# Graph layer with experts: flags of the general path moved behind the head statistics, matrix of the rows' own term built within the first loop steps

## The edit

VectorE computes the flags behind the head statistics, no longer ahead of them. The sums over rows are collected in `ps3`, not in `ps2`, whose banks the first loop steps use. `kv` is built for both halves at once, by four functions that VectorE runs at the ends of the loop's steps -1, 0, 1 and 2. Only the first scatter of TensorE (it writes `ps3`), ScalarE's fifth clearing of `agg` and the queue that loads rows for the mix still wait for `kv`; ScalarE waits for the last use of the heads ahead of the loop instead.

```diff
--- before.py
+++ after.py
@@ -155,7 +155,8 @@
         rep = sb(compose, "rep", [M, 2, 128])
         compose.close()
         sq = sb(early, "sq", [P, JB * H, HC])
-        kv_tmp = sb(early, "kv_tmp", [128, 3, 128])
+        kv_tmp = sb(early, "kv_tmp", [128, 2, 2, 128])
+        kv_wt = sb(early, "kv_wt", [128, 2, 2, 128])
         sum_diag = sb(early, "sum_diag", [128, 2, 128])
         pick = sb(early, "pick", [128, 2, M, 3])
         pick_m = sb(early, "pick_m", [128, 2, 3])
@@ -163,7 +164,7 @@
         kb_col = sb(early, "kb_col", [128, 2])
         vw_bc = sb(early, "vw_bc", [128, D])
         vb_bc = sb(early, "vb_bc", [128, D])
-        kv_col = sb(early, "kv_col", [128, 2])
+        kv_col = sb(early, "kv_col", [128, 2, 2])
         head_block = sb(early, "head_block", [128, 128])
         hstat = sb(early, "hstat", [P, 3, J * H])
         hx = sb(early, "hx", [P, JB, 2, 129])
@@ -460,7 +461,7 @@
 
             sp.wait_ge(xn_written, 16 * 2 * NB)
             sp.wait_ge(edges_ready, 1)
-            sp.wait_ge(kv_ready, 2)
+            sp.wait_ge(kv_ready, 1)
             for j in range(J):
                 if j:
                     sp.wait_ge(mix_t, j)
@@ -677,13 +678,13 @@
                     for jj in range(j0, j1):
                         for c in range(2):
 
-                            mm = pe.matmul(ps2[:, c, 0:129], hx[:, jj, c, 0:128], hx[:, jj, c, :], start=False, stop=False,
+                            mm = pe.matmul(ps3[:, c, 0:129], hx[:, jj, c, 0:128], hx[:, jj, c, :], start=False, stop=False,
                                            skip_group_check=True)
                     mm.then_inc(head_used[k], 1)
 
             pe.wait_ge(sums_ready, 1)
             for c in range(2):
-                mm = pe.matmul(ps3[:, 0, c * 128:(c + 1) * 128], ones[:, :], sum_diag[:, c, :], start=True, stop=True)
+                mm = pe.matmul(ps3[:, c, 256:384], ones[:, :], sum_diag[:, c, :], start=True, stop=True)
             mm.then_inc(rows_ready, 1)
 
             def turn_z(i, o):
@@ -775,6 +776,8 @@
                 pe.wait_ge(main.sel, RING * i + o + 1)
                 if not isinstance(i, int) or o >= 2:
                     pe.wait_ge(main.added, RING * i + o - 1)
+                if isinstance(i, int) and i == 0 and o == 0:
+                    pe.wait_ge(kv_ready, 1)
                 scatter_mm(s, r).then_inc(main.scattered, 1)
 
             def scatter_mm(s, r):
@@ -787,7 +790,6 @@
                                        start=(tt == 0), stop=(tt == TG - 1))
                 return mm
 
-            pe.wait_ge(kv_ready, 2)
             pe.wait_ge(sel_padded, 1)
 
             def step(i, k):
@@ -1122,10 +1124,13 @@
             def clear(i, k):
 
                 if isinstance(i, int) and 0 <= k < 6:
+                    if k == 4:
+                        act.wait_ge(kv_ready, 1)
                     act.activation(agg[:, k, :], zero[:, 0:1].to_broadcast([128, NW]), ACT.Copy).then_inc(agg_zeroed, 1)
 
             act.wait_ge(xn_written, 16 * 2 * NB)
-            act.wait_ge(kv_ready, 2)
+            for k in (0, 1):
+                act.wait_ge(head_used[k], NB)
 
             def step(i, k):
                 copy_z(i, k + 1)
@@ -1309,19 +1314,12 @@
             dve.wait_ge(spread_col, 1)
             dve.tensor_copy(base_i[:, :], ps1[0:1, 1, 0:G]).then_inc(base_ready, 1)
             dve.tensor_reduce(far_flags[:, 0:1], ps1[0:1, 1, 128:128 + G], AX.X, ALU.max).then_inc(base_ready, 1)
-            dve.wait_ge(short_col, 1)
-            own(dve.tensor_reduce(far_flags[:, 1:2], ps1[0:1, 1, 256:384], AX.X, ALU.min))
-            dve.wait_ge(base_ready, 2)
-            dve.tensor_scalar(far_flags[:, 2:3], far_flags[:, 0:1], float(WIN), None, ALU.is_ge)
-            own(dve.tensor_scalar(far_flags[:, 3:4], far_flags[:, 1:2], SHORT, None, ALU.is_lt))
-            dve.tensor_tensor(spread_i[:, :], far_flags[:, 2:3], far_flags[:, 3:4], ALU.max).then_inc(flag_ready, 1)
-
             dve.wait_ge(consts_ready, 10)
             for c in range(2):
                 ins = dve.tensor_reduce(pick_m[:, c, :], pick[:, c, :, :].rearrange("p u m -> p m u"), AX.X, ALU.add)
             own(ins)
             for c in range(2):
-                ins = dve.memset(ps2[:, c, 0:129], 0.0)
+                ins = dve.memset(ps3[:, c, 0:129], 0.0)
             ins.then_inc(banks_cleared, 1)
 
 
@@ -1364,6 +1362,13 @@
                 if b >= 2:
                     quotients(b - 2)
 
+            dve.wait_ge(short_col, 1)
+            own(dve.tensor_reduce(far_flags[:, 1:2], ps1[0:1, 1, 256:384], AX.X, ALU.min))
+            dve.wait_ge(base_ready, 2)
+            dve.tensor_scalar(far_flags[:, 2:3], far_flags[:, 0:1], float(WIN), None, ALU.is_ge)
+            own(dve.tensor_scalar(far_flags[:, 3:4], far_flags[:, 1:2], SHORT, None, ALU.is_lt))
+            dve.tensor_tensor(spread_i[:, :], far_flags[:, 2:3], far_flags[:, 3:4], ALU.max).then_inc(flag_ready, 1)
+
             dve.wait_ge(w_mm, 5)
             own(dve.tensor_tensor(w_f[:, 0:M], w_f[:, 0:M], w_q[:, :], ALU.add))
             for c in range(2):
@@ -1374,30 +1379,9 @@
 
             for k in (0, 1):
                 dve.wait_ge(head_used[k], NB)
-            dve.wait_ge(mixw_loaded, 64)
             for c in range(2):
-                ins = dve.tensor_scalar(sum_diag[:, c, :], ident[:, :], ps2[:, c, 128:129], None, ALU.mult)
+                ins = dve.tensor_scalar(sum_diag[:, c, :], ident[:, :], ps3[:, c, 128:129], None, ALU.mult)
             ins.then_inc(sums_ready, 1)
-            dve.wait_ge(rows_ready, 1)
-            for c in range(2):
-                cs = slice(c * 128, (c + 1) * 128)
-                own(dve.tensor_scalar(kv_col[:, 0:1], kb_col[:, c:c + 1], float(N), None, ALU.mult))
-                own(dve.scalar_tensor_tensor(out=kv_col[:, 1:2], in0=ps2[:, c, 128:129], scalar=kw_col[:, c:c + 1],
-                                             in1=kv_col[:, 0:1], op0=ALU.mult, op1=ALU.add))
-                own(dve.scalar_tensor_tensor(out=kv_tmp[:, 0, :], in0=ps2[:, c, 0:128], scalar=kw_col[:, c:c + 1],
-                                             in1=vw_bc[:, cs], op0=ALU.mult, op1=ALU.mult))
-                own(dve.scalar_tensor_tensor(out=kv_tmp[:, 1, :], in0=vb_bc[:, cs], scalar=kv_col[:, 1:2],
-                                             in1=kv_tmp[:, 0, :], op0=ALU.mult, op1=ALU.add))
-                own(dve.scalar_tensor_tensor(out=kv_tmp[:, 2, :], in0=ps3[:, 0, cs], scalar=kb_col[:, c:c + 1],
-                                             in1=vw_bc[:, cs], op0=ALU.mult, op1=ALU.mult))
-                own(dve.tensor_tensor(kv_tmp[:, 0, :], kv_tmp[:, 1, :], kv_tmp[:, 2, :], ALU.add))
-                own(dve.tensor_tensor(kv_tmp[:, 1, :], kv_tmp[:, 0, :], head_block[:, :], ALU.mult))
-
-                dve.scalar_tensor_tensor(out=kv[:, c, :], in0=ident[:, :], scalar=2.0, in1=kv_tmp[:, 1, :],
-                                         op0=ALU.mult, op1=ALU.add).then_inc(kv_ready, 1)
-                dve.wait_ge(kv_ready, c + 1)
-
-
             def products(i, o):
 
                 if not group(i, o):
@@ -1538,7 +1522,39 @@
             def add_to(win, s):
                 return dve.tensor_tensor(win, win, ps3[:, s, 2 * WIN:8 * WIN].rearrange("p (k w) -> p k w", w=WIN), ALU.add)
 
-            dve.wait_ge(kv_ready, 2)
+            def kv_weights():
+
+                dve.wait_ge(mixw_loaded, 64)
+                dve.tensor_scalar(kv_col[:, 0, :], kb_col[:, :], float(N), None, ALU.mult)
+                for k, col in ((0, kw_col), (1, kb_col)):
+                    ins = dve.tensor_tensor(kv_wt[:, k, :, :], vw_bc[:, :].rearrange("p (c f) -> p c f", c=2),
+                                            col[:, :].unsqueeze(2).to_broadcast([128, 2, 128]), ALU.mult)
+                own(ins)
+
+            def kv_bias():
+
+                own(dve.tensor_tensor(kv_col[:, 1, :], ps3[:, :, 128], kw_col[:, :], ALU.mult))
+                own(dve.tensor_tensor(kv_col[:, 1, :], kv_col[:, 1, :], kv_col[:, 0, :], ALU.add))
+                own(dve.tensor_tensor(kv_tmp[:, 1, :, :], vb_bc[:, :].rearrange("p (c f) -> p c f", c=2),
+                                      kv_col[:, 1, :].unsqueeze(2).to_broadcast([128, 2, 128]), ALU.mult))
+
+            def kv_sums():
+
+                dve.wait_ge(rows_ready, 1)
+                dve.tensor_tensor(kv_tmp[:, 0, :, :], ps3[:, :, 0:128], kv_wt[:, 0, :, :], ALU.mult)
+                own(dve.tensor_tensor(kv_wt[:, 1, :, :], ps3[:, :, 256:384], kv_wt[:, 1, :, :], ALU.mult))
+                own(dve.tensor_tensor(kv_tmp[:, 0, :, :], kv_tmp[:, 0, :, :], kv_tmp[:, 1, :, :], ALU.add))
+
+            def kv_whole():
+
+                own(dve.tensor_tensor(kv_tmp[:, 0, :, :], kv_tmp[:, 0, :, :], kv_wt[:, 1, :, :], ALU.add))
+                own(dve.tensor_tensor(kv_tmp[:, 0, :, :], kv_tmp[:, 0, :, :],
+                                      head_block[:, :].unsqueeze(1).to_broadcast([128, 2, 128]), ALU.mult))
```

(7 more changed lines are left out.)

## The computation

```python
xn = layernorm(x)                       # rows, no weights
# 1: messages over edges, summed by destination
s0, s1 = linear(xn[src]);  h0, h1 = tensor_product(s0, s1, edge direction);  h0, h1 = linear(h0, h1)
act = softmax(concat(leaky_relu(h0) @ lsc, zeros));  o = tensor_product(h0, h1, edge direction)
gnn = xn + segment_sum(act * o, dst)
# 2: linear attention in each of 8 heads of 32 features, on all rows
q = heads(xn)
k = kln_weight * (q - mean) / (std + EPS) + kln_bias       # per head
v = vln_weight * (q - mean) / (std + EPS) + vln_bias
mix = q @ (einsum("nd,ne->de", k, v) / N) + xn
x = x + gnn + mix
# 3: two of 8 experts for each row
x = x + moe(layernorm(x))
```

## Baseline

| | |
|---|---|
| time, median of 3 runs | 1244.15 us (1243.99 to 1247.13) |
| profiled execution, its own time | 1242.12 us |
| its span in the trace | 1240.4 us |
| mean granted TensorE clock | 0.937 of full speed |
| PE busy | 1088.9 us, 88% |
| DVE busy | 756.7 us, 61% |
| ACT busy | 608.1 us, 49% |
| POOL busy | 599.7 us, 48% |
| chain of waits: POOL xg L550 | 22% |
| chain of waits: PE, all lines | 46% |

### Its profile

One profiled execution on the slowest core, in us unless ns is written; L12 is line 12 of the kernel. 1 busy time (PEld: TensorE's weight loads), 2 busy tenths in 40 slices (PEclk: granted clock), 3 DMA queues, 4 the chain that ended last, 5 costly groups with the idle time before them and its releaser, 6 DMA issues.

```text
span 1240.4 us, 27166 instructions
## 1 busy us (share of the span) xinstructions
PE 1088.9 (88%) x8051; PEld 1034.5 (83%) x8052; DVE 756.7 (61%) x1935; ACT 608.1 (49%) x1935; POOL 599.7 (48%) x674
## 2 busy tenths in 40 slices
PE   1256999999999999999989998699999999999950
PEld 1155999999999999999989987699999999999940
DVE  6686899999999999999973446222223222322306
ACT  3218655555555555555532230555655665566510
POOL 2570777777777777777700000344434443443310
PEclk8578999999999999999997996899999999999985
DMA  6530233333333333333301117711111111111138
GB/s 168 153 92 20 86 111 108 108 110 106 109 108 107 110 107 109 108 104 103 101 5 34 34 43 301 300 35 38 38 34 34 38 38 34 36 36 38 30 99 228
DMA packets 40483, 111.58 MB, mean 90 GB/s; under 512 B 13550, under 2 KB 17058, under 8 KB 37639
## 3 DMA queue, kind: packets, MB, share of 16 engines
q0 software_dynamic: 25344, 69.24, 19.0%
q1 hardware_dynamic: 14788, 39.26, 9.9%
q10 hardware_dynamic: 308, 2.56, 0.9%
HBM read 94.08 MB, written 16.94 MB: 90 GB/s over the span
## 4 chain that ended last, share of the span: by engine, by line
PE 46%; POOL 22%; issue 15%; DVE 8%; DMA 4%; ACT 3%; SPq 0%; DVEq 0%; POOLq 0%; ACTq 0%
POOL xg L550 22%; PE ps L936 16%; PE ps L950 16%; PE ps L786 3%; PE ps L840 2%; PE ps L837 2%; DMA y_all<-expert_out_rows 2%; PE ps L896 1%; DMA xg<-xn_rows,idx_st 1%; PE ps L920 1%; DVE x_sb L1816 1%; PE ps L835 1%; PE ps L865 1%; DVE ln_stats L1275 1%; PE ps L680 1%
## 5 line engine op out<-in xcount | busy, mean ns | idle before, releaser
L550 POOL DMA_INDIRECT xg<-xn_rows,idx_st x416 | 423.4, 1018 | 186.9 <-issue 124.9
L786 PE MATMUL ps<-sel,xg 128*128 128x120 f32 x2496 | 300.7, 277 | 10.0 <-DVE agg L1539 9.4
L786 PEld LDWEIGHTS ps<-sel,xg 128*128 128x128 f32 x2496 | 286.3, 192 | 23.2 <-issue 18.3
L936 PEld LDWEIGHTS ps<-xst,w_st 128*128 128x128 f32 x1792 | 210.1, 193 | 5.6 <-issue 2.8
L936 PE MATMUL ps<-xst,w_st 128*128 128x128 f32 x1792 | 210.7, 276 | 2.3 <-ACT ht_sb L1227 1.7
L1227 ACT ACTIVATE ht_sb<-ps,b_cur 128x128 f32<-128x128 f32 x448 | 128.0, 369 | 160.9 <-PE ps L936 160.9
L950 PE MATMUL ps<-w_sb,ht_sb 128*128 x896 | 202.8, 379 | 0.8 <-DVE y_sb L1789 0.8
L606 POOL DMA_INDIRECT expert_out_rows<-y_sb,put_st x56 | 86.0, 1535 | 206.9 <-DVE y_sb L1789 162.0
L950 PEld LDWEIGHTS ps<-w_sb,ht_sb 128*128 128x128 f32 x896 | 166.4, 191 | 21.5 <-issue 1.2
L1090 ACT ACTIVATE e<-ps,neg_top 128x65 f32<-128x65 f32 x416 | 125.6, 319 | 57.2 <-DVE neg_top L1434 57.0
L1062 ACT ACTIVATE zt<-ps 128x512 f32<-128x512 f32 x104 | 62.9, 605 | 168.3 <-PE ps L701 168.3
(11 more groups left out here) (260 smaller groups left out, 1366.6 us busy)
## 6 DMA issues: line engine op xcount, KB each, us to landing
w_sb<-in_L_ffn_W SPq DMA_DIRECT2D x16, 1024.0 KB, 6.8
xg<-xn_rows,idx_st POOLq DMA_INDIRECT x416
y_all<-expert_out_rows SPq DMA_DIRECT2D x3, 1120.0 KB
x_sb<-in_x SPq DMA_DIRECT2D x5, 560.0 KB
xn_rows<-xn_sb SPq DMA_DIRECT2D x5, 560.0 KB
xn_t<-xn_rows SPq DMA_DIRECT2D x25, 112.0 KB
out<-x_sb SPq DMA_DIRECT2D x5, 560.0 KB
expert_in_rows<-xf_sb SPq DMA_DIRECT2D x12, 224.0 KB
```

What stands on the lines that cost most here:

```text
L550: pool.indirect_dma_start(xg[:, s, tt, M:M + D], None, xn_dram, bass.IndirectOffsetOnAxis(ap=idx_st[:, s, tt:tt + 1], axis=0)).then_inc(ma ...
L786: mm = pe.matmul(ps3[:, s, col:col + n], xg[:, r, tt, lhs0:lhs0 + 128], sel[:, s, lo:lo + n], start=(tt == 0), stop=(tt == TG - 1))
L936: mm = pe.matmul(h_of(c), w1_st[:, s, kc, c, :], xst[:, s, kc, :], start=(kc == 0), stop=(kc == 1))
```

## Expected

The prediction took the kernel to be bound by a chain from VectorE's setup into the edge loop, then through GpSimd's gathers. It summed 7.6 + 6.0 - 1 = 12.6 us off 1244.15, so 1231.5 us, range 1227.5 to 1238.0.

## Measured

Faster: a run takes 1.2% less time than it did.

| | before | changed |
|---|---|---|
| time, median | 1244.16 us | 1230.36 us (1226.07 to 1234.78) |
| ratio to before | 1 | 0.9883, 95% interval 0.9856 to 0.9911 |
| profiled execution, its own time | 1242.12 us | 1226.07 us |
| its span | 1240.4 us | 1224.3 us |
| DVE busy | 756.7 us | 757.3 us |

The changed kernel is faster by 13.8 us. VectorE has as much to do as before; what changed is when it does it.

The account below looks back on a forecast made before the run.

Parts of the forecast that it names:

- Moving the flags saves 7.6 us: VectorE's setup: flags moved behind head statistics let the first reduction of squares start at 47.9, not 55.47; 7.6 us saved.
- The matrix takes 6.0 us off the path: VectorE's setup, between the end of sum_diag (85.81) and of the last kv (91.80): 6.0 us leave the path.
- At most 1 us: Four loop steps, paced by ScalarE's clearing of agg: about 5 us of work comes back, at most 1 us shows.
- The strongest way to the other side: Returned work delays first steps fully, statistics stay bound by ScalarE's weight copies, later gathers collide: 1245 us or more; slower 0.02.
- the sum: Whole kernel: 7.6 for the flags + 6.0 for the matrix - 1 coming back = 12.6 us off 1244.15.

## Review

### Why the prediction was right

The main cause of the 13.8 us: VectorE's path through the setup became 13.95 us shorter (from the last operation ahead of the flags' old place to the loop's first product, 53.92 us before and 39.97 us changed). The first scatter came earlier by as much, and the gathers behind it, which follow each other almost without a gap on GpSimd, took the whole shift to the end of the loop. The first gather that waits for a scatter moved from 125.18 to 111.28 us of the span, the last of the loop from 617.94 to 603.86 us. The loop itself took as long as before, 492.8 and 492.6 us from the one to the other, so nothing was gained or lost inside it.

Point by point, with what the prediction said:

- Moving the flags saves 7.6 us: right, 7.61 us by the trace. VectorE had stood idle for 9.46 us behind TensorE's weight products; the head statistics behind it didn't need their result. It now waits 2.47 us for ScalarE's squares in place of that. In their new place the flags stand in a wait for TensorE, which became shorter by their length (1.37 to 0.69 us). With the flags alone moved, the kernel took 1235.5 us against 1244.8 us on the same chip.
- The matrix takes 6.0 us off the path: 6.27 us by the trace. With the matrix part alone the kernel took 1235.0 us. Built in one piece ahead of the loop, for both halves at once, the first product came 5.09 us behind the start of the sums' diagonal (`sum_diag`), against 7.05 us before and 0.78 us in the changed kernel: 4.3 us of the part come from the placing in the loop's steps. Of the other 2.0 us, 0.8 come from joining the halves and 0.8 from a wait for TensorE's row sums that the new order fills with work.
- "At most 1 us" of that work shows again in the steps: next to nothing of it showed. The first scatter came 29.54 us behind the diagonal with the work and 29.61 us without it; ScalarE's fifth clearing came 27.63 and 27.54 us behind it. The steps are paced by ScalarE, which copies, exponentiates and clears almost without a gap (busy for 19.97 of the 20 us from 95 to 115 us of the span). VectorE waits for it: in the four steps that got the work, these waits fell from 1.56, 1.49, 1.76 and 4.03 us to 0.33, 0.64, 0.51 and 2.78 us, by 4.6 us in all, for operations of 4.4 us. The work went into idle time. With the work done twice the first scatter came at 29.30 us, but ScalarE's fifth clearing at 28.38 us, 0.75 us later. This term and the 6.0 were mis-sized by 1.3 us together: 12.6 us forecast, 13.9 us by the trace.
- The strongest way to the other side was that the returned work delays each step by its length, that the statistics stay bound by ScalarE's weight copies, and that later gathers collide with VectorE. The work delayed ScalarE by 0.1 us at most, the copies cost 2.47 us, of which the sum held 1.9, and the loop's gathers took no longer.

Waits of VectorE in the first 125 us (us in total, times, longest), before and changed. The second has one step more in this time.

```profile
DVE hid L1456 <- ACT o L1107: 10.6, 6, 4.0
```

```profile
DVE hid L1440 <- ACT o L1109: 6.9, 7, 2.8
```

The Trainium skill, in Perfetto Trace Analysis, section Optimization Strategy, says that where the most-contended engine changes over a kernel, interleaving its regimes can help. This trace agrees: the setup's path runs mostly over VectorE, the first steps are paced by ScalarE, and 4.4 us of VectorE's work cost at most 0.1 us there.

That the median fell by 13.8 us, so close to the 13.9 us of the gathers, is partly luck: the profiled execution took 16.1 us less than the one before (2.0 us of it behind the loop), and on another occasion the medians lay 17.7 us apart.

Open: the medians of the two parts fell by 9.8 and 9.4 us, together more than that of the whole. The traces do add up: VectorE's path to the loop's first product is 6.3 us shorter with the matrix part alone, 7.5 us with the flags alone and 13.95 us with both, and the loop's last gather comes 6.2, 6.8 and 14.1 us earlier. The profiled execution of the kernel before took 1242.1 us, 2.7 us less than the median of 1244.8 us beside which the parts stand, so the excess lies in executions without a trace. Executions of the changed kernel spread over 1226 to 1235 us, and those before over 1242 to 1248 us. In the traces, the stretch from the loop's last gather to the end took 620.4 to 624.2 us, and 620.8 and 623.5 us in two executions that differ only in the doubled matrix work, which is long over by then. Why it varies isn't shown, so differences of some 3 us between medians aren't explained by the change.

### What to carry to other kernels

Look for work on the setup's path that nothing near needs, and for a wait that it brings along: the result may be due hundreds of microseconds later. A part that the loop needs only several steps in can be built inside the first steps, if another engine paces them; the idle time of the engine in those steps, and what its waits end on, say how much fits (here 4.4 us fitted; with the work doubled VectorE's waits in three of these steps were gone, and the pacing engine came 0.75 us later). A shift of the loop's start is worth its full length where a queue behind it (here the gathers) runs back to back to the loop's end.

### What the runs showed of the hardware

An operation of VectorE on twice the elements cost much less than two. These are the sums of two terms, on 128 elements before and on 256 in the changed kernel.

```profile
88.22 0.29 DVE L1393 TENSOR_TENSOR kv_tmp<-kv_tmp 128x128 f32<-128x128 f32 x1
```

```profile
94.42 0.41 DVE L1550 TENSOR_TENSOR kv_tmp<-kv_tmp,kv_wt 128x256 f32<-128x256 f32 x1
```

That is 0.29 against 0.41 us, and it is why 12 operations for both halves, 4.40 us from the first to the end of the last, could take the place of 16, 5.18 us. The Trainium skill, in VectorE: DVE Perf Modes, section Rules for kernel authors, says of chained operations: "Minimize op *count*, not sems". The trace agrees, with these numbers.

The granted TensorE clock in the first steps differed between executions. The first scatter, the same 24 matmuls, took 2.84 us where the clock granted during it was 1.00 of full speed (the upper of its two levels, 2.4 GHz), as in the kernel before and the changed one; it took 3.28, 3.45 and 3.52 us where the mean during it was 0.86, 0.82 and 0.80, with the matrix part alone, the flags alone and the matrix in one piece. A shift of a few microseconds there is best read from distances between rows of one engine that doesn't depend on it.
